# Taking the inverse roots of a fused two-layer kernel's layer norms on GpSimd, by one power each, in a new hand-written order

## The chip, the cores and the metric

The kernel runs on all 8 NeuronCores of one Trainium2 chip. Each core computes two of the sixteen sequences and exchanges nothing with the others. The metric is the device time in microseconds of the slowest core, the median of the runs.

## The reference

All in float32: 16 sequences of 256 tokens with 128 channels. Two mixed layers, each a layer norm, an attention-like part and a feed-forward-like part on the same normalised input, with a residual.

```python
def _layernorm(x, eps=1e-05):
    return (x - x.mean(-1)) / sqrt(x.var(-1) + eps)

xn = _layernorm(x)
x  = x + fast_weights(xn) + L0_ffn(xn)
xn = _layernorm(x)
x  = x + L1_attn(xn) + L1_ffn(xn)

# fast_weights: q = l2_normalize(rms_norm(xn @ Wq)) per head, 4 heads;
#               out = W1 (silu(W0 q) * (W2 q)); one chunk, so the weight updates are never used
# L0_ffn: 2 layers of
#   q, k, v = split(shift_token(x) @ wqkv); q, k = l2norm(q) * qs, l2norm(k) * ks; rotary; 8 heads
#   x = x + local_attention(q, k, v) @ wo          # windows of 64, looking one window back
#   h = _layernorm(shift_token(x)) * lg + lb
#   a, g = split(h @ w1 + b1); x = x + (a * gelu(g)) @ w2 + b2
# L1_attn: softmax attention + attention on 4-token means + softmax over the 64 largest scores
# L1_ffn: router, top 2 of 8 experts; relu(x @ w1 + b1) @ w2 + b2, weighted sum
```

## The kernel before

Each core holds its two sequences as slots 0 and 1, each as two tiles of 128 tokens. All activations stay in SBUF; each slot owns four PSUM banks, `ps0` and `ps1`. The work of a slot is cut into beats, grouped in strands: `a` and `b` are the first layer and the second norm of slots 0 and 1 (`MAIN`), `f` the fast weights of both slots (it borrows `ps1`), `p` and `q` the second layer's attention, `m` and `n` its mixture of experts, `w` the splitting of weights into a high and a low part (`SPLITS`). `TURNS` holds, for each of the four compute engines, a string written out by hand: the order in which the engine takes the strands' next beats. Each engine runs its beats in just that order; what a beat needs from another engine it waits for by semaphore, and so holds up all that is queued behind it on its engine.

Ahead of their beats the engines have prologues. SP issues the loads: slot 0's `x`, the weights of q and k, slot 1's `x`, and the rest. ScalarE issues `ident` and `tables`. TensorE runs ten warming products on `ident`. GpSimd waits for `ident` and converts it, waits for `tables` and multiplies the rotary tables, waits for `small` and scales a bias, and issues the three loads that round weights to the high part (L385 to L387).

A layer norm happens four times in each slot: at the beats `start`/`turn_x` (the first norm), `ln`/`ln_out` in each of the two inner layers, and `x1`/`y` (the second outer norm). The steps of each: VectorE takes statistics and writes the variance plus 1e-5 into `vareps`, two columns, one for each tile (`moments`, L659). ScalarE waits for it in `ln_root_of` and takes exp(-0.5 ln v) by two activations into `rstd` (`rsqrt`, L455 and L457). VectorE waits for `rstd_ready` in `normalise`, refines the root by one Newton step of three small instructions (L645, L626, L647), and scales the two tiles (L667) into `xn`, or into `yn`, which lies in the buffer of `tables`. TensorE transposes them. The l2 norms of q and k and the norms of `f` use the same `rsqrt` and `newton`.

At `turn_x` ScalarE copies the transposed slot into `hT` (two parts, L470 and L471) and `xT` (L472). The first products of q and k (`qk`) read `hT`; ScalarE squares them (L496) and copies q (L499). The first beat of `f` on TensorE needs `xT` of both slots, and slot 1's `qk` waits until `f` has left `ps1`. The copy of slot 1's first rotated q and k (`turn`, L512) waits until all of `wqkv1` has been split, since it overwrites it.

Of the kernel before, what the change touches and what calls it, by code (L numbers as in the profile page):

```python
# [10 lines left out]
ALU = mybir.AluOpType  # L11
# [3 lines left out]
P = 128  # L15
# [3 lines left out]
TILES = S // P  # L19
NT = SLOTS * TILES  # L20
NH, DH, DHID = 4, 32, 64
DEPTH, HEADS, DIM_HEAD, WINDOW = 2, 8, 64, 64
# [24 lines left out]
def layer_beats(l):  # L47
# [31 lines left out]
           "m": (0, MIXTURE), "n": (1, MIXTURE), "w": (0, SPLITS)}  # L79

TURNS = {
    "PE": "aaabbfaaaaaaaaaafffaaffbaabbbbbbaaaaaaaaaabbabbababaabbaaabbaaaabbaabbbbbbbaabababbaabbbaabbbbaabbaaaaaabbababbbabbaaabbabbabbbbpbpmmmmmbmmbmmmbbbmmmmbmbmqqmmmnnnnmmmnnnmnnnnmmmnnnmnnnnnmmmnnnnmnqqqqqqqqqqqqnnppppppppppppmmmnnnnnqqqqppppnpqpnnqmnabmnwwwwwwwwwwwwwww",
    "DVE": "aabbaaffaaaafaaaafffaaaaabbaaaaabbaaabbbbaaaabbbbaaabbbaaaabbbbbabbbaaabbbbaabbaabaaabbbbbaaaaaaaabbbbbaaaabbbbbaaaaabbbbbbbbaammmbbbbppppmmmmpbbmmbbbmmmmppbbnnnmmmmqqqqqmmmmqnnnnppnnpqnnnnqmmmmqqnnnnnnnnqqqpppmmmmnnnnppppqqqqnnnnnnnnmmmmpppqqqmmmnnnwwwwwwwwwwwwwww",
    "Activation": "aaabbfaafaaaaaafaafaabaaaabbaaaaaaabbbbabbabbaabbaababbbaabbaaaabbbbbaabbaabbaabbabaaabbaabbaaaaabbbbabbaabbbabbbaaabbaabbbbbmbppbmmmmbbmmmmmbbbmbmmmmbnqqmmmmnnnnmmmmnnnnnnmmmnnnnppppppppppmnnnnqqqqqqqqqqnnnnmmmmqqqqppppnnnnnnnppmmmqqpqnnnnabffpqmmnnwwwwwwwwwwwwwww",
    "Pool": "aaaaaaaaaaaawwwwwwwwwwbbbbbbbbaaaaaaaaaaaaaaaaabbbbaaaaaaaaaaaaabbbbbbbbbbbbbbbbbwwbbbbbbbbbbbbbaaaaaaaaaaaaaaaaawwwaaaaabbbbbbbbbbbbbbbbbbbbbbpppppppppppqppppqqqqqqqqqqqqqqaabbffffffpppppqqqqqmmmmmmmmmmmmmmmmmmmmmmmmmmmmmmmmmmmmnnnnnnnnnnnnnnnnnnnnnnnnnnnnnnnnnnnn",
}


# [8 lines left out]
def build(nc, x_d, out_d, w):  # L97
    ctx = ExitStack()
    with ctx:
        def sb(name, shape, dt=F32):  # L100
            return ctx.enter_context(nc.sbuf_tensor(name, shape, dt))
# [51 lines left out]
        rstd = sb("rstd", [P, NT])  # L153
        vareps = sb("vareps", [P, NT])
        newt = sb("newt", [P, NT, 16])
        ln_root = sb("ln_root", [P, 1])
        fw_n = sb("fw_n", [P, NT + NT * NH])
        fw_r = sb("fw_r", [P, NT + NT * NH])
        fw_t = sb("fw_t", [P, NT + NT * NH])
# [186 lines left out]
        def _(pool):  # L346
            n_link = 0

            def link(ins):

                nonlocal n_link
                n_link += 1
                ins.then_inc(pool_link, 1)
                pool.wait_ge(pool_link, n_link)
# [31 lines left out]
            nc.gpsimd.dma_start(wqkv1_hi[:], w["wqkv"][1]).then_inc(loaded["wqkv1_hi"], 16)  # L386
            nc.gpsimd.dma_start(m_w1_hi[:], w["m_w1"]).then_inc(loaded["m_w1_hi"], 16)  # L387

            def beat(s, name, a, t):
                j = TILES * s + t  # L390
                if name == "split_qkv":
                    pool.wait_ge(loaded["wqkv1"], 16)
                    pool.wait_ge(loaded["wqkv1_hi"], 16)
                    n = slice(INNER * t, INNER * (t + 1))
                    split_weight(wqkv1_hi[:, n], wqkv1_lo[:, n], wqkv1[:, n])
                if name == "split_w1":
                    pool.wait_ge(loaded["w1"], 16)
                    pool.wait_ge(loaded["w1_hi"], 16)
                    n = slice(HALF * t, HALF * (t + 1))
                    split_weight(w1_hi[:, a, n], w1_lo[:, a, n], w1[:, a, n])  # L400
                if name == "split_up":
                    pool.wait_ge(loaded["m_w1"], 16)
                    pool.wait_ge(loaded["m_w1_hi"], 16)
                    split_weight(m_w1_hi[:, a], m_w1_lo[:, a], m_w1[:, a])
                if name == "ln_out":
                    pool.wait_ge(gs["hnT_ready"][s], a + 1)
                    nc.gpsimd.tensor_tensor(x_lo[:, s, AT:], hnT[:, s], x_hi[:, s, AT:].bitcast(F32), ALU.subtract
                                            ).then_inc(gs["lo_ready"][s], 1)
                if name == "y":
                    pool.wait_ge(g["yT_ready"], s + 1)  # L410
                    link(nc.gpsimd.tensor_copy(x_hi[:, s, AT:], yT[:, s]))
                    nc.gpsimd.tensor_tensor(x_lo[:, s, AT:], yT[:, s], x_hi[:, s, AT:].bitcast(F32), ALU.subtract
                                            ).then_inc(gs["lo_ready"][s], 1)
                if name == "norm" and t == 0:
                    pool.wait_ge(tab_ready, a + 1)
                    pool.wait_ge(gs["qc_ready"][s], a + 1)

                    pool.wait_ge(gs["qkn_ready"][s], unit(a, t))
                    sin_part(a, s, t, 0)
                if name == "rot":  # L420
                    pool.wait_ge(gs["qn_ready"][s], unit(a, t))
                    if t == 1:
                        sin_part(a, s, t, 0)
                    sin_part(a, s, t, 1).then_inc(gs["r_ready"][s], 1)
                if name == "scores":
                    pool.wait_ge(gs["raw_ready"][s], t + 1)
                    pool.nop(nofuse=True)
                    if t == 1:
                        nc.gpsimd.tensor_copy(csc[j][:, 0:P], raw[j][:, 0:P])
                    nc.gpsimd.tensor_tensor(csc[j][:, tok(t)], raw[j][:, tok(t)], causal, ALU.add).then_inc(gs["cm_ready"][s], 1)  # L430
                if name == "sparse":

                    j = TILES * s + a
                    pool.wait_ge(gs["top_ready"][s], a + 1)
                    link(nc.gpsimd.tensor_tensor(wrk[j], wrk[j], raw[j][:, 0:S], ALU.subtract))
                    pool.nop(nofuse=True)
                    link(nc.gpsimd.tensor_scalar(wrk[j], wrk[j], 0.0, None, ALU.is_lt))
                    nc.gpsimd.tensor_tensor(wrk[j], wrk[j], raw[j][:, 0:S], ALU.mult).then_inc(gs["sp_ready"][s], 1)
# [5 lines left out]
        def _(act):  # L444
# [6 lines left out]
            def rsqrt(out, x, scale, bias, ready):  # L451

                nonlocal n_link
                n_link += 1
                nc.scalar.activation(out, x, ACT.Ln, scale=scale).then_inc(act_link, 1)  # L455
                act.wait_ge(act_link, n_link)
                nc.scalar.activation(out, out, ACT.Exp, scale=-0.5, bias=bias).then_inc(ready, 1)  # L457

            def ln_root_of(s, k):
                act.wait_ge(gs["var_ready"][s], k + 1)  # L460
                js = slice(TILES * s, TILES * (s + 1))
                rsqrt(rstd[:, js], vareps[:, js], 1.0, 0.0, gs["rstd_ready"][s])

            def beat(s, name, a, t):
                j, bank = TILES * s + t, ps[s]
                if name == "start":
                    ln_root_of(s, 0)
                if name == "turn_x":
                    act.wait_ge(g["xnT_done"], s + 1)
                    nc.scalar.copy(hT[0:64, s, 0:S], bank[0:64, 0, 0:S])  # L470
# [63 lines left out]
                if name == "wo":  # L534
                    act.wait_ge(gs["mlp_product"][s], product(a, "x1T"))
                    nc.scalar.copy(hT[0:64, s, 0:S], stream(s)[0:64]).then_inc(gs["h2_ready"][s], 1)
                if name == "ln":
                    ln_root_of(s, 1 + a)
                if name == "ln_out":
                    act.wait_ge(loaded["small"], 16)  # L540
                    act.wait_ge(gs["mlp_product"][s], product(a, "hnT"))
# [13 lines left out]
                if name == "down" and a < DEPTH - 1:  # L555
                    act.wait_ge(gs["mlp_product"][s], product(a, "x2T"))
                    nc.scalar.activation(x_hi[0:64, s, 0:S], stream(s)[0:64], ACT.Identity, bias=b2[0:64, a:a + 1]
                                         ).then_inc(gs["hi_ready"][s], 1)
                if name == "x1":
                    ln_root_of(s, 1 + DEPTH)  # L560
                if name == "y":
                    act.wait_ge(g["yTp_done"], s + 1)
                    nc.scalar.copy(yT[:, s, :], bank[:, MISC, 0:S]).then_inc(g["yT_ready"], 1)
# [45 lines left out]
        def _(dve):  # L609
# [11 lines left out]
            def link(ins):  # L621

                dve.wait_ge(dve_link, linked(ins))
# [10 lines left out]
            nc.vector.memset(third[:, 0:2], 1.0 / 3.0)  # L634
            nc.vector.memset(third[:, 2:3], 1.0 / (3.0 * COMP))
            nc.vector.memset(v[:, :, :, :, DIM_HEAD:].rearrange("p s t h n -> p (s t h) n"), 1.0)
            nc.vector.memset(ln_root[:], 0.5 * math.log(LN_SCALE)).then_inc(memsets_done, 1)

            dve.wait_ge(memsets_done, 1)
# [3 lines left out]
            def newton(y, x, t):  # L643

                link(nc.vector.scalar_tensor_tensor(t, y, -0.5, y, ALU.mult, ALU.mult))  # L645
                link(vt(t, t, x, ALU.mult))
                return nc.vector.scalar_tensor_tensor(y, t, 1.5, y, ALU.add, ALU.mult)  # L647
# [12 lines left out]

            def normalise(s, k, src, dst, ready):
                dve.wait_ge(gs["rstd_ready"][s], k + 1)
                r = slice(TILES * s, TILES * (s + 1))
                link(newton(rstd[:, r], vareps[:, r], newt[:, r, 0]))
                for t in tiles:
                    j = TILES * s + t
                    last = nc.vector.tensor_scalar(dst[:, j], src(t), meanvar[:, j, 0:1], rstd[:, j:j + 1],  # L667
                                                   ALU.subtract, ALU.mult)
                last.then_inc(ready, 1)
# [642 lines left out]
```

## Time and profile before

| | |
|---|---|
| median of 3 runs | 217.32 us (216.24 to 217.84) |
| the profiled execution's own time | 216.76 us |
| its span on the slowest core (6), first to last instruction | 215.0 us (the eight cores: 211.7 to 215.0) |
| busy: TensorE, VectorE, ScalarE, GpSimd | 86%, 65%, 58%, 29% |
| mean granted TensorE clock, core 6 and median of the dies | 0.976, 0.984 and 0.984 |

The profile is of one execution. Times in it count from the core's first instruction. The profiled execution's own time exceeds its slowest span by what lies around the instructions. Where no core is named, a row is of core 6, the slowest.

### The profile page before, as it was taken

What the parts mean: (1) busy time and instruction counts of PE and PEld (TensorE: products, weight loads), DVE (VectorE), ACT (ScalarE), POOL (GpSimd) and SP (SyncE); (2) the same over time, 40 slices, a digit from 0 to 9 for tenths busy, and PEclk for the clock granted to TensorE, in tenths of its full rate; (3) what the DMA queues carried; (4) which work ended last, traced back from release to release, by engine and by line L of the source; (5) the groups of instructions that cost most, each with busy time, mean ns of one, the idle gap of its engine ahead of it and who ended that gap; (6) DMA issues with size and microseconds to landing.
All of it is one profiled execution on the core that took longest, in us unless ns stands there. A gap on an engine that the chain in (4) does not pass through costs nothing.

```text
span 215.0 us, 4220 instructions; the slowest of 8 cores (211.7 to 215.0 us)
## 1 busy us (share of the span) xinstructions
PE 184.4 (86%) x1564; PEld 154.6 (72%) x1564; DVE 140.0 (65%) x439; ACT 124.2 (58%) x279; POOL 62.3 (29%) x73
## 2 busy tenths in 40 slices
PE   3748598976989987799988797888999999999994
PEld 3624378555667865687766596767999999999994
DVE  2346957477765776647896344668769999944632
ACT  3246355673478765677863666358835663859550
POOL 0453269932040053240316610101003005660000
PEclk9997889999999999999999969999999999999999
DMA  5999999000200002000000039000000000000001
GB/s 98 317 281 353 313 356 280 12 3 0 49 3 0 0 3 50 0 3 0 6 0 0 3 95 327 21 0 2 3 2 0 3 0 2 3 0 3 0 0 49
DMA packets 5394, 14.19 MB, mean 66 GB/s; under 512 B 461, under 2 KB 3327, under 8 KB 4991
## 3 DMA queue, kind: packets, MB, share of 16 engines
q1 hardware_dynamic: 4655, 9.76, 15.0%
q0 software_dynamic: 432, 3.58, 4.8%
q10 hardware_dynamic: 288, 0.59, 1.4%
q8 instruction: 12, 0.20, 0.4%
q14 instruction: 7, 0.06, 0.1%
HBM read 12.60 MB, written 0.26 MB: 60 GB/s over the span
## 4 chain that ended last, share of the span: by engine, by line
PE 68%; DVE 15%; ACT 12%; issue 3%; DMA 1%; DVEq 0%; ACTq 0%
PE ps L914 58%; PE ps L921 5%; PE ps L917 5%; ACT bufC L529 3%; DVE bufB L626 2%; DVE ge L801 2%; DVE xn L667 2%; ACT bufA L496 1%; DMA ident<-in_ident 1%; DVE stats L653 1%; DVE qk_n L747 1%; ACT bufB L517 1%; ACT ge L552 1%; ACT bufB L499 1%; DVE newt L626 1%
## 5 line engine op out<-in xcount | busy, mean ns | idle before, releaser
L378 POOL TENSOR_TENSOR bufA<-bufB,tab_sin 128x512 f32<-128x512 f32 x16 | 23.1, 1457 | 47.8 <-DVE qk_n L748 24.5
L914 PE MATMUL ps<-m_w,qkT 128*128 128x128 f32 x256 | 31.2, 276 | 0.0
L586 ACT ACTIVATE qkT<-ps,small 128x256 f32<-128x256 f32 x64 | 25.4, 474 | 9.5 <-PE ps L914 9.4
L914 PEld LDWEIGHTS ps<-m_w,qkT 128*128 128x128 f32 x256 | 29.8, 192 | 0.2 <-ACT qkT L586 0.2
L914 PE MATMUL ps<-x_hi,m_w_hi 128*128 128x256 f32 x64 | 20.1, 314 | 0.0
L914 PE MATMUL ps<-x_hi,m_w_lo 128*128 128x256 f32 x64 | 18.0, 281 | 0.0
L914 PE MATMUL ps<-x_lo,m_w_hi 128*128 128x256 f32 x64 | 17.9, 280 | 0.0
L771 DVE TENSOR_REDUCE ssq<-ps 128x8 f32<-128x1024 f32 x8 | 9.8, 1220 | 11.8 <-PE ps L914 11.8
L917 PE MATMUL ps<-ident,bufB 128*128 128x128 f32 x104 | 14.9, 278 | 1.3 <-DVE bufB L626 1.3
L914 PEld LDWEIGHTS ps<-qkT 64*128 64x128 f32 (+1 forms) x256 | 12.2, 161 | 5.3 <-issue 3.4
L914 PE MATMUL ps<-qkT 64*64 64x64 f32 (+2 forms) x256 | 15.5, 271 | 0.0
L914 PE MATMUL ps<-wqkv,hT 128*128 128x512 f32 x24 | 12.0, 624 | 3.1 <-ACT xT L472 1.3
L863 DVE SCALAR_TENSOR_TENSOR fast<-ps,comb,fast 128x128 f32<-128x128 f32 x32 | 9.5, 342 | 7.6 <-PE ps L914 7.6
L917 PEld LDWEIGHTS ps<-ident,bufB 128*128 128x128 f32 x104 | 11.6, 142 | 3.3 <-DVE bufB L626 2.1
L626 DVE TENSOR_TENSOR bufB<-ps,ssq 128x512 f32<-128x512 f32 (+1 forms) x16 | 13.2, 825 | 0.6
L496 ACT ACTIVATE bufA<-ps 128x1024 f32<-128x1024 f32 x8 | 8.1, 1018 | 9.3 <-PE ps L914 9.3
L631 DVE MATCH_REPLACE8 bufB<-top,bufB 128x256 f32<-128x256 f32 x32 | 12.8, 407 | 0.2 <-issue 0.2
L914 PEld LDWEIGHTS ps<-x_hi,m_w_hi 128*128 128x128 f32 x64 | 12.1, 189 | 0.3
L914 PEld LDWEIGHTS ps<-x_hi,m_w_lo 128*128 128x128 f32 x64 | 12.1, 189 | 0.2
L914 PEld LDWEIGHTS ps<-x_lo,m_w_hi 128*128 128x128 f32 x64 | 12.1, 189 | 0.0
L631 DVE MAX8 top<-bufB 128x8 f32<-128x256 f32 x32 | 11.9, 410 | 0.0
L521 ACT ACTIVATE bufB<-ps,ssq,q_factor 128x128 f32<-128x128 f32 x32 | 11.5, 468 | 0.0
(205 smaller groups left out, 428.6 us busy)
## 6 DMA issues: line engine op xcount, KB each, us to landing
m_w<-in_m_w SPq DMA_DIRECT2D x2, 2048.0 KB, 18.2
m_w_hi<-in_m_w POOLq DMA_DIRECT2D x1, 2048.0 KB, 23.1
vmix<-v SPq DMA_DIRECT2D x8, 130.0 KB, 6.2
qkT<-in_wqkv SPq DMA_DIRECT2D x1, 768.0 KB, 20.5
wqkv_hi<-in_wqkv POOLq DMA_DIRECT2D x1, 768.0 KB, 18.0
bufC<-in_w SPq DMA_DIRECT2D x1, 684.0 KB, 13.0
w_hi<-in_w POOLq DMA_DIRECT2D x1, 684.0 KB, 14.0
tables<-in_tables ACTq DMA_DIRECT2D x1, 512.0 KB, 7.3
```

The costliest lines, as they stand in the source:

```text
L378: return nc.gpsimd.tensor_tensor(bufA[:, j, hs].rearrange("p h (a n) -> p h a n", a=2), halves[:, :, ::-1], tab, ALU.mult)
L496: nc.scalar.activation(bufA[:, j].rearrange("p (a h) n -> p a (h n)", a=2), bank[:, 2 * t:2 * t + 2, :], ACT.Square).then_inc(gs["qk_sq"][ ...
L521: last = nc.scalar.activation(bufB[:, j].rearrange("p a b -> p (a b)")[:, h * P:(h + 1) * P], bank[:, 2 * t + h // 4, P * (h % 4):P * (h % ...
L529: nc.scalar.copy(bufC[:, j].rearrange("p (a h) n -> p a (h n)", a=2), bank[:, 2 * t:2 * t + 2, :]).then_inc(gs["pT_ready"][s], 1)
L586: last = nc.scalar.activation(hbuf[:, s, a % 2, 2 * t + i, :], bank[:, 1 - t, S * i:S * (i + 1)], ACT.Relu, bias=m_b1[:, a, 2 * t + i:2 * ...
L626: return nc.vector.tensor_tensor(out, a, b, op)
L631: return op(*args, **kw)
L771: link(nc.vector.tensor_reduce(ssq[:, j, 8:16], sim, AX_X, ALU.max))
L863: last = nc.vector.scalar_tensor_tensor(y_out[:, u], bank[:, EXPERT_OUT, tok(i)], comb[:, u, a:a + 1], y_out[:, u], ALU.mult, ALU.add)
L914: return nc.tensor.matmul(out, a, b, start=start, stop=stop, skip_group_check=shared)
L917: return nc.tensor.transpose(out, a, ident[:])
L921: return nc.tensor.matmul(out, a, ident[:], start=start, stop=stop, is_transpose=True, skip_group_check=shared)
```

## The change

`ln_root_of` moves from ScalarE's program to GpSimd's, and becomes one `tensor_tensor` with the operation power: `vareps` to the power of a new two-column tile `root` that VectorE fills with -0.5 at the start. The three beats that called it on ScalarE (`start`, `ln`, `x1`) now call it on GpSimd, at the place of those beats in GpSimd's string. `normalise` on VectorE loses the Newton step and uses the root as it comes. GpSimd first waits for the memsets; its prologue is otherwise untouched. The other uses of `rsqrt` and `newton` stay. All four strings of `TURNS` are new.

```diff
     "DVE":
-    "aabbaaffaaaafaaaafffaaaaabbaaaaabbaaabbbbaaaabbbbaaabbbaaaabbbbb...
+    "baabaaffaaaafaaaaffaafaaabbbbaaaaaaaabbbbaaaabbaabbabbbaaaaabbbbb...
     "Pool":
-    "aaaaaaaaaaaawwwwwwwwwwbbbbbbbbaaaaaaaaaaaaaaaaabbbbaaaaaaaaaaaaabb...
+    "baaaaaaaaaaaawwwwwbbbbbbbwwaaaaaaaaaaaaaaaaabbbbwwaaaaaaaaaaaaabbb...
...
+        root = sb("root", [P, TILES])
...
         @block.gpsimd
+            pool.wait_ge(memsets_done, 1)
...
             nc.gpsimd.dma_start(m_w1_hi[:], w["m_w1"]).then_inc(loaded["m_w1_hi"], 16)
 
+            def ln_root_of(s, k):
+                pool.wait_ge(gs["var_ready"][s], k + 1)
+                js = slice(TILES * s, TILES * (s + 1))
+                nc.gpsimd.tensor_tensor(rstd[:, js], vareps[:, js], root[:], ALU.pow).then_inc(gs["rstd_ready"][s], 1)
+
             def beat(s, name, a, t):
                 j = TILES * s + t
+                if name == "start":
+                    ln_root_of(s, 0)
+                if name == "ln":
+                    ln_root_of(s, 1 + a)
+                if name == "x1":
+                    ln_root_of(s, 1 + DEPTH)
...
         @block.scalar
-            def ln_root_of(s, k):
-                act.wait_ge(gs["var_ready"][s], k + 1)
-                js = slice(TILES * s, TILES * (s + 1))
-                rsqrt(rstd[:, js], vareps[:, js], 1.0, 0.0, gs["rstd_ready"][s])
-
...
         @block.vector
+            nc.vector.memset(root[:], -0.5)
...
             def normalise(s, k, src, dst, ready):
                 dve.wait_ge(gs["rstd_ready"][s], k + 1)
-                r = slice(TILES * s, TILES * (s + 1))
-                link(newton(rstd[:, r], vareps[:, r], newt[:, r, 0]))
```

Written out with the beats that do something on the engine (strand, beat, layer, tile), the strings' first parts are, before and after:

```
GpSimd  before  a.norm 0 0, a.norm 0 1, a.rot 0 0, a.rot 0 1, four w1 splits, three wqkv splits, three up splits, b.norm 0 0, ... b.rot 0 0, a.ln_out 0, b.rot 0 1
GpSimd  after   b.start, a.start, a.norm 0 0, a.norm 0 1, a.rot 0 0, a.rot 0 1, four w1 splits, one wqkv split, b.norm 0 0, ... b.rot 0 0, two wqkv splits, a.ln 0, a.ln_out 0, b.rot 0 1, two up splits
VectorE before  a.start, a.turn_x, b.start, b.turn_x, a.norm 0 0, f.fw_norm, ...
VectorE after   b.start, a.start, a.turn_x, b.turn_x, a.norm 0 0, f.fw_norm, ...
ScalarE both    a.start, a.turn_x, a.qk 0 0, b.start, b.turn_x, f.fw_q, a.norm 0 0, a.qk 0 1, f.fw_norm, ...
TensorE before  a.turn_x, a.qk 0 0, b.turn_x, f.fw_q, a.qk 0 1, a.v 0 0, ...
TensorE after   a.turn_x, b.turn_x, a.qk 0 0, f.fw_q, a.qk 0 1, a.v 0 0, ...
```

Further on: GpSimd takes slot 1's `ln` of layer 0 right behind slot 0's `rot` of tile 1 in layer 1. At slot 0's last norm VectorE takes slot 1's `mean` between `x1` and `y`. In layer 1 TensorE takes slot 1's `turn` of tile 0 ahead of slot 0's `wo`, and of tile 1 ahead of slot 0's `ln_out`.

## Rows read from the trace of the kernel before

**Rows 1.** The page's first line and busy shares.
```profile
span 215.0 us, 4220 instructions; the slowest of 8 cores (211.7 to 215.0 us)
...
PE 184.4 (86%) x1564; PEld 154.6 (72%) x1564; DVE 140.0 (65%) x439; ACT 124.2 (58%) x279; POOL 62.3 (29%) x73
```
**Rows 2.** The chain that ended last, in order of time: start, us, what.
```profile
10.01 1.97 PE ps L914 x4
...
14.46 0.61 DVE xn L667 x2
...
16.46 0.38 ACT xT L472
```
**Rows 3.** Busy time by stretch: stretch, its length, busy us, clock, DMA.
```profile
37.40:160.00 122.60, 107.31 (x1005) 85.12 (x1006) 79.72 (x209) 77.11 (x148) 32.37 (x28) 0.99 0.09 26
160.00:215.00 55.00, 52.05 (x431) 50.55 (x429) 39.15 (x162) 30.55 (x91) 12.44 (x20) 1.00 0.02 6
```
**Rows 4.** GpSimd's instructions in order of time (start, us, ...), first 40 us.
```profile
8.58 0.72 POOL L361 TENSOR_TENSOR tab_cos<-tables 128x256 f32<-128x256 f32 x1 [4.61 <-DMA tables<-in_tables]
...
10.42 0.72 POOL L361 TENSOR_TENSOR tab_cos<-tables 128x256 f32<-128x256 f32 x1
...
14.18 0.23 POOL L371 TENSOR_SCALAR a_bqs<-small 128x1 f32<-128x1 f32 x1 [2.21 <-DMA small<-in_small]
...
15.78 0.55 POOL L387 DMA_DIRECT2D m_w_hi<-in_m_w  x1
...
28.67 3.53 POOL L378 TENSOR_TENSOR bufA<-bufB,tab_sin 128x512 f32<-128x512 f32 x2 [5.15 <-DVE bufB L626]
```
**Rows 5.** ScalarE's instructions in order of time, first 17 us.
```profile
1.67 1.28 ACT L447 ACT_TABLE_LOAD   x1 [1.67 <-PEq L1299]
4.97 0.20 ACT L455 ACTIVATE rstd<-vareps 128x2 f32<-128x2 f32 x1 [2.02 <-DVE vareps L659]
...
8.72 0.36 ACT L470 COPY hT<-ps 64x256 f32<-64x256 f32 x1 [3.31 <-PE ps L917]
...
9.49 0.37 ACT L472 COPY xT<-ps 128x256 f32<-128x256 f32 x1
...
12.92 0.58 ACT L499 COPY bufB<-ps 128x512 f32<-128x512 f32 x1
...
15.69 0.37 ACT L470 COPY hT<-ps 64x256 f32<-64x256 f32 x1 [1.85 <-PE ps L917]
```
**Rows 6.** TensorE's instructions in order of time: slot 1's first transposes.
```profile
15.12 0.54 PE L917 MATMUL ps<-ident,xn 128*128 128x128 f32 x2 [3.16 <-DVE xn L667]
```
**Rows 7.** The chain on core 0, in order of time.
```profile
9.96 3.46 PE ps L914 x4
...
18.06 0.38 ACT xT L472
```
**Rows 8.** Spans and mean granted TensorE clock of the cores.
```profile
core 0: 214.6 us, clock 0.984
```
**Rows 9.** VectorE's instructions in order of time, slot 0's first inner norm.
```profile
58.13 0.17 DVE L659 TENSOR_SCALAR vareps<-meanvar 128x2 f32<-128x2 f32 x1
...
59.40 0.73 DVE L667 TENSOR_SCALAR xn<-ps,meanvar,rstd 128x128 f32<-128x128 f32 x2
```
**Rows 10.** TensorE's waits by releaser: us in total, times, longest.
```profile
PE ps L921 <- DVE xn L667: 3.1, 4, 1.2
...
PE ps L917 <- DVE tables L667: 0.9, 1, 0.9
```
**Rows 11.** GpSimd and VectorE in order of time, slot 1's first inner norm.
```profile
84.05 2.50 POOL L378 TENSOR_TENSOR bufA<-bufB,tab_sin 128x512 f32<-128x512 f32 x2 [4.50 <-DVE bufB L626]
...
86.87 0.17 DVE L659 TENSOR_SCALAR vareps<-meanvar 128x2 f32<-128x2 f32 x1
```
**Rows 12.** GpSimd's splits of `wqkv1`, and ScalarE's first copy behind them.
```profile
35.66 3.71 POOL L382 TENSOR_TENSOR wqkv_lo<-qkT,wqkv_hi 128x512 fp32r<-128x512 f32 x3
...
59.43 1.01 ACT L512 COPY qkT<-ps 128x1024 f32<-128x1024 f32 x1 [0.66 <-PE ps L921]
```

More of the change, by code:

```diff
@@ L81 @@
 TURNS = {
[L82 to L85, printed above, removed]
+    "PE": "aabbafaaaaaaaaaafffaaffaabaabbaabbbbaabbaaaaabbababaabbabbaaaaaabbaabbbbbbbaabababbaabaabbbbbbaaaabbaaabbaabbabbabbaaabbabbabbbbpbpmmmmmbmmbmmmbbbmmmmbmbmmmqqmnnnnmnnnnnnmmnnnnmmmmnnnnnmppppppppppppnnnmnnnnnmmnnnmmqqqqqqqqqqqqmmnppppnnnqqqqpqpmqnabmnwwwwwwwwwwwwwww",
+    "DVE": "baabaaffaaaafaaaaffaafaaabbbbaaaaaaaabbbbaaaabbaabbabbbaaaaabbbbbbbbaaabbbbaaaabbbaaabbbbbaaaaaaaabbbbbaaaabbbbbaaaabbbbbabbbaammmbbbbppppmmmmpbbmmbbbpmmmmpbbnnnmmmmqqqpppnnnnnnmmmmqqnnnnqqqpppnnnnmmmmqqnnnnmmmmnnnnnnnnqqqppppqqqqmmmmpppnnnnqqqmmmnnnwwwwwwwwwwwwwww",
+    "Activation": "aaabbfaafaaaaaafaafaaabaaabbaaaaaaabbbbbbabbaaabbaababbbaabbaaaaaabbbbbbaabbbaabbabaaabbaabbbbbbaaaaabbabbaababbbbbaaaaabbbbbmbppmmmmbbbmmmmmmbbbbmmmbmnqqmmmnnnmnnnnnnnppppppppppmmmmnnnmmmnnnnmnppnnnnnnnmmmqqqqqqqqqqppnnnnqqqqmmmmppnqqnnnpqabffpqmmnnwwwwwwwwwwwwwww",
+    "Pool": "baaaaaaaaaaaawwwwwbbbbbbbwwaaaaaaaaaaaaaaaaabbbbwwaaaaaaaaaaaaabbbbbbbbbbbbbbbbbbbbbbbbbbbbbbaaaaaaaaaaaaaaaaawwwwwwaaaaabbbbbbbbbbbbbbbbbbbbbbpppppppppppqqqqqqqqqqqqqqqppppaabbffffffpppppqqqqqmmmmmmmmmmmmmmmmmmmmmmmmmmmmmmmmmmmmnnnnnnnnnnnnnnnnnnnnnnnnnnnnnnnnnnnn",
 }
@@ L457, in rsqrt @@
                 nc.scalar.activation(out, out, ACT.Exp, scale=-0.5, bias=bias).then_inc(ready, 1)
-            def ln_root_of(s, k):
-                act.wait_ge(gs["var_ready"][s], k + 1)
-                js = slice(TILES * s, TILES * (s + 1))
-                rsqrt(rstd[:, js], vareps[:, js], 1.0, 0.0, gs["rstd_ready"][s])
             def beat(s, name, a, t):
                 j, bank = TILES * s + t, ps[s]
-                if name == "start":
-                    ln_root_of(s, 0)
                 if name == "turn_x":
@@ L536, in beat @@
                     nc.scalar.copy(hT[0:64, s, 0:S], stream(s)[0:64]).then_inc(gs["h2_ready"][s], 1)
-                if name == "ln":
-                    ln_root_of(s, 1 + a)
                 if name == "ln_out":
@@ L558, in beat @@
                                          ).then_inc(gs["hi_ready"][s], 1)
-                if name == "x1":
-                    ln_root_of(s, 1 + DEPTH)
                 if name == "y":
```

## The prediction

> **What bounds the kernel now.** I read the page's head and busy shares first [rows 1]: TensorE is busy for 86% of a 215.0 us span, VectorE, ScalarE and GpSimd for much less. That says where a shared throughput limit would lie, but not where the time goes in a stretch in which every engine waits for one chain. So next comes the chain that ended last, in order of time [rows 2]. Its first stretch is a relay: slot 0's first products (10.01), ScalarE's passes over them, slot 1's normalisation (14.46) and ScalarE's last copy of slot 1's transposed input (16.46 to 16.84). The fast weights strand, and through the shared banks of `ps1` all of slot 1, begin only there. Third, the busy time by stretch [rows 3]: from 37.4 to 160 us TensorE is busy for 107.3 of 122.6 us, and for 52.0 of the last 55.0. So a layer norm made shorter can win only what TensorE idles there, 15.3 us in all for every cause, and next to nothing at the end. Before 37 us nothing covers a delay of the head of the chain.
>
> The change touches eight layer norm roots: two at the start, six later.
>
> **Part 1: the two roots at the start move behind GpSimd's prologue.** In the profile ScalarE takes slot 0's first root at 4.97 [rows 5]. GpSimd's program puts its beats last. Ahead of them it waits for `tables` (8.58), for `small` (14.18), and issues three DMAs, the last from 15.78 to 16.33 [rows 4]. The diff leaves those in place, so neither first root can begin before 16.33, though slot 0's variance is there near 4.9. GpSimd's new order takes slot 1 first and then slot 0, while VectorE normalises slot 0 first: slot 0 pays for two roots.
>
> What one power on 128x2 costs, no row shows. The cheapest GpSimd row is 0.23 us for one element per partition [rows 4], the dearest elementwise one 3.53 for two, or 1.77 each, for 512 products per partition; a root would then cost as much as 256 products. Nothing lets it cost less than the fixed 0.23. I take 0.6: a power must cost many products, yet the count is two, so it lies nearer to the short row. The ends 0.23 and 1.8 are kept. The Trainium skill (GPSIMD Engine Reference, section 3.1) puts GpSimd's elementwise work at about twice VectorE's time; by it, an estimate, a root would be twice the 0.17 of VectorE's small step on the same 128x2 [rows 9], and the sum below would end some 1.6 us lower. No row here shows a power, so I don't build on it.
>
> From 16.33: two roots 1.2, with the handover 17.55; normalising 0.61 [rows 2], 18.16; the two transposes 0.04 + 0.54 [rows 6], 18.75; ScalarE's three copies, as from 8.72 to 9.86 [rows 5], 19.9; after the same 0.15 as before, slot 0's four products at 20.05. These took 1.97 on the profiled core and 3.46 on core 0 [rows 2, 7]. TensorE will by then have idled from its warming products to 18.2, where before it idled for little more than ScalarE's three copies. What decides between the two durations I can't read from these rows; after the longer idle I take the slow one, and keep the short one as the low end. That gives 23.5. ScalarE's square and copy took 1.50, to 13.50 [rows 5], so 25.05, and slot 1's three copies follow in its queue, 15.69 to 16.84, so 1.15: 26.2. Before, that point was 16.84. **Cost: 9.4 us** on this core, 7.9 with quick products. Core 0, which already had the slow ones, had the point at 18.44 [rows 7], so there it is 7.8. After it, core 0 needed 214.6 - 18.44 = 196.2 us and the profiled core 198.2 [rows 1, 8]; by both, the span without anything else would be 26.2 + 197.2 = 223.4.
>
> Beats of all engines behind this point stand in nearly the same order as before, up to the first attention, so the delay is carried along and not absorbed. The DMAs are not what comes last: the weights' splits, which do wait for loads, end at 35.66 + 3.71 = 39.4, and the first copy that needs the last of them ran at 59.43 [rows 12]. With GpSimd's own work 8 us later and two of those splits moved behind slot 1's rotation, they end near 61.5, while that copy moves to 67: hidden, with 5 us in hand.
>
> **Part 2: the six later roots get shorter.** From the end of `vareps` (58.13 + 0.17) to the normalisation (59.40) is 1.10 us [rows 9]: two ScalarE passes, three small VectorE steps and four handovers. In their place stands one root and two handovers, 0.66: 0.44 less. Five of the six hold TensorE up: it idled for 3.1 us in four waits on `xn` and 0.9 in one on `tables` (the buffer of `yn`) [rows 10], 4.0 in all, so the cut finds idle time to come out of; slot 1's last norm has other products beside it. At slot 0's last norm the new VectorE order puts slot 1's `mean` (0.9 us) between variance and normalisation, so that one gains only 0.2. Sum 0.44 x 4 + 0.2 = 2.0, less where another wait follows close behind: **gain 1.8 us**. With a root at 0.23 it would be 3.4 (then bound by that idle time), at 1.8 a loss of 3.8, since 1.8 + 0.06 exceeds 1.10 by 0.76 in each of five.
>
> Does GpSimd's queue hold a root up? Slot 1's root of layer 0 stands behind slot 0's second rotation, which ran from 84.05 to 86.55, and its variance ended at 87.04 [rows 11]: half a microsecond in hand. What waits behind a root on GpSimd are splits and rotations with slack. No cost, but with the first half microsecond of any speed-up used up there.
>
> **Part 3: freed engines and the new order.** VectorE loses 24 instructions of about 0.17 [rows 9] and ScalarE 16 of 0.20 [rows 5]. Apart from the places already counted that is cover, not chain. The new memset of `root` runs beside the wait for `ident`: nothing. The rest of the order moves beats against each other within the 15.3 us that TensorE idles between 37.4 and 160 [rows 3]; for one, slot 1's `turn` goes ahead of slot 0's `wo` and `ln_out` in layer 1, which fills a wait. No row can price an order. I take a gain of 1.0, with ends of 3 gained and 2 lost.
>
> **The sum.** Span 223.4 - 1.8 - 1.0 = 220.6. The profiled execution took 216.76 for a span of 215.0, so 1.8 lie around it: 222.4. Its own time is 0.6 below the median of the runs, 217.32, so I put the median at 222.5, some 2.4% slower. What a measurement of this kernel can tell from no change is about 1%.
>
> **The rivals.**
> *A cheap root, quick products and a good order* (0.15). Root 0.23: the start costs 0.75 less, so with quick products 7.1; 3.4 gained at the norms, 2 by the order: 1.7 net, about 218.8. For it: the profiled core had the quick products [rows 2]. Against: the longer idle ahead of them.
> *A dear root* (0.10). At 1.8 us the start costs 2.4 more and the norms lose 3.8 instead of gaining 1.8: 222.5 + 8.0 = 230.5. It turns from gain to loss at the norms where a root exceeds 1.04 us.
> *The first power alone is dear* (0.04). ScalarE has such a one-time cost, 1.28 us for a table load [rows 5]; the same on GpSimd, ahead of the first root, gives 223.8. Against: GpSimd's first product of 128x256 took 0.72, and so did the second [rows 4]. The Trainium skill (GPSIMD Engine Reference, section 2.1) gives some 6 us for the first call of a freshly loaded kernel; by that, an estimate, it would be 228.5. The trace shows no such cost at the first product.
> *The late start is absorbed, and the kernel is faster* (0.05). It decides by whether slot 1's first rotated q and k wait for the split weights rather than for slot 0: then the start costs nothing from 39.4 us on, and 1.8 + 1.0 gained give 214.5. Against: the 20 us between 39.4 and 59.43 [rows 12].
> *The relief isn't one* (inside the forecast's range): the norms gain nothing because transposes and products of the other slot fill the waits anyway; 224.3.
>
> **How the numbers follow.** The forecast has the remaining 0.66, between 219.5 and 226. For eight in ten the range takes in most of the cheap case and the near part of the dear ones: 218.6 to 227. Faster by over 1% (below 215.1): 0.05. Within 1% (up to 219.5): 0.15. Slower: 0.80.
>
> **What would show it.** In the profile after: GpSimd's first TENSOR_TENSOR on `rstd` at 16.3, an idle TensorE from its warming products to 18.2, the second slot's `xT` copy ending near 26 on most cores; from `vareps` to `xn` 0.66 us instead of 1.10; the stretches behind 37 us otherwise alike but shifted by about 8. The prediction is wrong if that shift shrinks on the way (then a load or a split bound the middle), if a root takes over a microsecond, or if TensorE's idle time behind the start changes by more than 3 us, which would be the order's doing.

## The result, and the profile after

The changed kernel takes 229.13 us (median of 4 runs, 228.05 to 241.87) against 216.79 for the kernel before. The highest run fell in a disturbed state of a die, so the ratio and the comparisons below go by the other three, whose median is 228.46. The ratio is 1.055 with a 95% interval of 1.047 to 1.063. That is 11.7 to 11.9 us slower, where 5.2 over the median of the first runs were forecast (222.5; range 218.6 to 227.0). The sign and the first mechanism were right, the size was not: the time lies above the range.

The page's first line and busy shares, to compare with [rows 1]:

```profile
span 226.6 us, 4190 instructions; the slowest of 8 cores (223.2 to 226.6 us)
...
PE 185.8 (82%) x1564; PEld 154.9 (68%) x1564; DVE 135.6 (60%) x416; ACT 120.8 (53%) x263; POOL 68.2 (30%) x81
```

TensorE's busy time has grown by 1.4 us, from 184.4 to 185.8, and the span by 11.6: some 10 of these are waiting. TensorE's waits by releaser say where (us in total, times, longest):

```profile
PE ps L919 <- DVE xn L669: 9.3, 1, 9.3
PE ps L916 <- DMA vmix<-v: 6.7, 1, 6.7
...
PE ps L923 <- DVE xn L669: 2.3, 3, 0.9
...
PE ps L919 <- DVE tables L669: 0.6, 1, 0.6
```

The first is the late start. The third and fourth answer to [rows 10]: 4.0 us in five waits for a normalised tile have become 2.9 in four. The second has no row before on core 6, where TensorE never waited for `vmix`; on cores 0, 3 and 4 of the same profile it waited for 0.3 to 0.6 us. So the kernel before had next to nothing in hand there. This wait is what the prediction lacks.

The chain that ended last, at its head (start, us, what), beside [rows 2]:

```profile
13.76 0.23 POOL a_bqs L374
...
15.41 0.53 POOL m_w_hi L390
15.94 1.43 POOL rstd L395 x2
17.39 0.61 DVE xn L669 x2
...
18.05 0.70 PE ps L919 x2
...
19.60 0.38 ACT xT L479
...
20.12 3.76 PE ps L916 x4
...
26.07 0.38 ACT xT L479
```

Both first roots begin when GpSimd's prologue ends, at 15.94, the two take 1.43, slot 0's products take the slow 3.76, and slot 1's `xT` is there at 26.45 instead of 16.84.

Further on in the same chain stands the piece that is new:

```profile
128.25 7.46 POOL m_w_lo L385 x6
135.72 0.02 issue
135.73 0.34 SPq L308
...
136.17 0.46 SPq L333
136.63 0.04 issue
136.68 10.11 DMA vmix<-v
```

And on TensorE in order of time (start, us, instruction, the idle time before it):

```profile
139.74 0.44 PE L919 MATMUL ps<-ident,tables 128*128 128x128 f32 x2 [0.65 <-DVE tables L669]
146.92 0.34 PE L916 MATMUL ps<-vmix,bufC 128*64 128x65 f32 x1 [6.74 <-DMA vmix<-v]
```

In the kernel before, the same steps (GpSimd's last three splits, SyncE's issues, TensorE's first product of `vmix`):

```profile
120.88 3.72 POOL L382 TENSOR_TENSOR m_w_lo<-m_w,m_w_hi 128x512 fp32r<-128x512 f32 x3
...
124.63 0.34 SPq L307 DMA_DIRECT2D m_w<-in_m_w  x1
125.06 2.21 SPq L332 DMA_DIRECT2D vmix<-v  x2
...
136.86 0.27 PE L914 MATMUL ps<-vmix,bufC 128*64 128x65 f32 x1
```

Read the chain backwards. TensorE waits for two small transfers of `vmix` (130 KB each) until 146.92. SyncE issues them behind the load of `m_w2` (2048 KB), and that load behind a wait for the last of all weight splits. GpSimd's new order puts six of these splits behind slot 0's `ln_out` of layer 1, where three stood, so they end at 135.7. In the kernel before the same load was issued at 124.63, and TensorE came to `vmix` at 136.9 without a wait. The issue is 11.1 us later, and two things make it so: the splits begin 7.4 us later (128.25 for 120.88), most of it the late start, and three more of them take another 3.7.

How the delay stands at each norm, from the starts of `vareps` (before, after, difference): slot 0 of layer 0 58.13, 64.80, 6.7; slot 1 of layer 0 86.87, 93.21, 6.3; slot 0 of layer 1 116.61, 123.11, 6.5; slot 0's last norm 134.44, 137.91, 3.5; then, behind the wait, slot 1 of layer 1 145.90, 158.28, 12.4; slot 1's last norm 158.16, 170.12, 12.0. The start's 9.6 us had shrunk to 3.5 when the wait for `vmix` more than tripled it.

### The profile page after: what moved, and what is told of

The parts are those of the page before. It is cut to its first block, busy times and chain, and to the rows that moved or that the text cites. A ratio compares the mean times of both kernels' runs of the same rounds, so it can differ in the third digit from the quotient of the medians.

```text
span 226.6 us, 4190 instructions; the slowest of 8 cores (223.2 to 226.6 us)
## 1 busy us (share of the span) xinstructions
PE 185.8 (82%) x1564; PEld 154.9 (68%) x1564; DVE 135.6 (60%) x416; ACT 120.8 (53%) x263; POOL 68.2 (30%) x81
## 4 chain that ended last, share of the span: by engine, by line
PE 59%; ACT 11%; DMA 9%; DVE 8%; POOL 6%; issue 4%; SPq 1%; DVEq 0%; POOLq 0%; ACTq 0%
PE ps L916 52%; DMA small<-in_small 4%; DMA vmix<-v 4%; PE ps L919 4%; PE ps L923 3%; POOL m_w_lo L385 3%; ACT bufC L536 3%; ACT bufA L503 2%; POOL rstd L395 2%; ACT bufB L524 1%; DVE ge L803 1%; DVE xn L669 1%; SPq L308 1%; DVE stats L657 1%; DVE bufB L629 1%
## 5 line engine op out<-in xcount | busy, mean ns | idle before, releaser
L589 ACT ACTIVATE qkT<-ps,small 128x256 f32<-128x256 f32 x64 | 26.0, 474 | 14.6 <-PE ps L916 14.6
L916 PE MATMUL ps<-wqkv,hT 128*128 128x512 f32 x24 | 15.8, 796 | 0.9 <-ACT xT L479 0.9
L395 POOL TENSOR_TENSOR rstd<-vareps,root 128x2 f32<-128x2 f32 x8 | 5.6, 706 | 34.4 <-DVE vareps L663 34.4
L749 DVE TENSOR_REDUCE qk_n<-bufA 128x16 f32<-128x1024 f32 x8 | 9.7, 1216 | 7.6 <-ACT bufA L503 7.3
L519 ACT COPY qkT<-ps 128x1024 f32<-128x1024 f32 x8 | 8.1, 1016 | 10.9 <-PE ps L923 10.8
```

Source lines behind the costliest of these rows:

```text
L395: nc.gpsimd.tensor_tensor(rstd[:, js], vareps[:, js], root[:], ALU.pow).then_inc(gs["rstd_ready"][s], 1)
L519: nc.scalar.copy(qkT[:, s, :, tok(t)], bank[:, 2 * t:2 * t + 2, :].rearrange("p a (b n) -> p (a b) n", n=P)).then_inc(gs["qkT_ready"][s], 1)
L589: last = nc.scalar.activation(hbuf[:, s, a % 2, 2 * t + i, :], bank[:, 1 - t, S * i:S * (i + 1)], ACT.Relu, bias=m_b1[:, a, 2 * t + i:2 * ...
L749: link(nc.vector.tensor_reduce(qk_n[:, j], bufA[:, j], AX_X, ALU.add))
L916: return nc.tensor.matmul(out, a, b, start=start, stop=stop, skip_group_check=shared)
```

## The experiments

The first theory: the late start, and SyncE's queue, are two faults that add up, and what is left of the change is a gain. Its rivals: the new order itself costs the rest; the next wait takes the place of the one that is taken away; the late start is absorbed. Times are medians, ratios are to the kernel before on the same chip.

**1. `vmix` ahead of `m_w2`, nothing else.**

```diff
             mix_values(1, 0)
+            mix_values(1, 1)
             sp.wait_ge(weights_split, len(SPLITS))
             load("m_w2", m_w2[:], w["m_w2"])
-            mix_values(1, 1)
```


> The changed kernel, with slot 1's second pair of small vmix transfers issued ahead of SyncE's wait for the split weights and of the 2 MB load of m_w2, which they stood behind. Theory (queue): moving the last six splits behind slot 0's ln_out moved the load and the vmix transfers too, and TensorE's 6.7 us wait for vmix is most of what I had not counted. Then that wait goes, and the time is 221 to 223 us (229.1 less 6.7 and what the lower clock after it cost). Rival (next wait): the experts' weights m_w2, released by the same splits, hold TensorE up a little later, and the time stays above 226. Rival (order): the new order itself costs the 6 us, the wait for vmix only covers it, and again it stays above 226.

221.67 us, ratio 1.022 (1.019 to 1.026): 6.8 us less than the changed kernel (7.0 by the ratios). TensorE's wait for `vmix` is gone from its list, and none took its place, though `m_w2` itself is issued as late as in the changed kernel (136.87; there 135.73). SyncE's issues on the slowest core:

```profile
116.66 1.92 SPq L333 DMA_DIRECT2D vmix<-v  x2
136.87 0.34 SPq L308 DMA_DIRECT2D m_w<-in_m_w  x1
```

So it was the small transfers' place in the queue, not the weights. Both rivals fall. The edit moves them ahead of the wait and of the load at once; either alone was not run. Behind the wait but ahead of the load they would be issued by 136.2 and, with the 2.2 us that the quickest of this kernel's eight `vmix` transfers took, be there near 138.4, before TensorE came at 140.2: an estimate by which the load ahead of them is needed for the wait, as much as the late splits. The time is also within a microsecond of the forecast's 222.5, which had no such wait.

**2. First roots back on ScalarE.** With the new first turns of TensorE and VectorE this would deadlock (slot 1's root would stand behind slot 0's products, and these behind slot 1's transposes), so these first turns are as before.

```diff
-    "PE": "aabba...
+    "PE": "aaabb...
...
-    "DVE": "baab...
+    "DVE": "aabb...
...
         @block.gpsimd
-                if name == "start":
-                    ln_root_of(s, 0)
...
         @block.scalar
+                if name == "start":
+                    first_root_of(s)      # wait for var_ready, then rsqrt as before
...
         @block.vector     # normalise
+                if k == 0:
+                    link(newton(rstd[:, r], vareps[:, r], newt[:, r, 0]))
```


> The changed kernel, with the first root of each slot back on ScalarE with the Newton step, and with the first five turns of TensorE and the first four of VectorE as before (the new ones would deadlock with it). The six later roots stay on GpSimd, the late splits too. Theory: the late start goes (slot 1's xT copy ends near 17 instead of 26), of which some 6.5 us still stood at the end of the first inner layer; the wait for vmix stays at 6 to 7 us, since the splits come with slot 0. So 221 to 223 us. Rival (the late start is absorbed): within 1.5 us of the changed kernel's 229. Rival (clock): the late start also cost through the lower clock that followed it, and 219 or less.

219.52 us, ratio 1.014 (1.006 to 1.022): 8.9 less than the changed kernel. The wait for `vmix` is still there, 5.1 us. The expectation was 221 to 223; the start costs more than what had survived of it at the inner norms. Why shows in experiment 3.

**3. Both mendings together.**


> Both edits of the two kernels before it together: first roots on ScalarE, vmix ahead of m_w2; six later roots on GpSimd and the rest of the new order stay. Theory: what is left of the change is its gain, 1.8 us from six shorter norms and about 1 from the order: 213 to 215.5 us. Rival (the relief is no relief): 216 to 218, as before the change.

211.77 us, ratio 0.977 (0.973 to 0.981), faster than was expected; once more, on another occasion, beside experiment 9:


> The kernel with both mendings once more, on the same chip as the one with the early roots, so that the two can be compared: 211 to 212.5 us, 2.0 to 2.5% less than the kernel before.

212.28 us, ratio 0.980 (0.977 to 0.984). The runs add up: from 216.6 of the kernel before, 4.8 less with both mended; the late start adds 221.67 - 211.77 = 9.9, the late `vmix` 219.52 - 211.77 = 7.8; together 229.5, where the changed kernel took 228.5. (By the ratios: 0.977 + 0.045 + 0.037 = 1.059, inside the 1.047 to 1.063 of the changed kernel.) So the two faults are independent as far as these intervals can tell. The late start did not shrink on its way, as the list of norms seemed to say. Experiments 1 and 3 differ in the start alone: as means of the eight cores slot 1's `xT` is 9.4 us later, and the six later `vareps` are later by 8.9, 8.9, 8.9, 9.0, 9.0 and 9.0. What the changed kernel wins by its norms and its order in that stretch hid this.

**4. The order without the move.** The kernel before with the four new strings (first turns of TensorE and VectorE as before); all roots on ScalarE with Newton.


> The kernel before with the four new strings of turns (but for the first turns of TensorE and VectorE, which stay as before, or it would deadlock). All roots on ScalarE with Newton. Theory (queue): the late splits alone bring the wait for vmix, 5 to 7 us on TensorE; without it the order is within 1 us of nothing: 221 to 224 us. Rival (the norms' move is at fault, not the order): 215.5 to 218.

234.47 us, ratio 1.079 (1.072 to 1.087): slower than the changed kernel, and far above both expectations. It isn't the wait for `vmix`, of which core 3, whose rows these are, has none, and the slowest core 1.5 us. VectorE's waits for the root on core 3:

```profile
DVE newt L645 <- ACT rstd L457: 15.5, 8, 3.8
```

In the kernel before that wait was 6.3 us in 8 (core 6). TensorE's waits for a normalised tile grew with it, from 4.0 us to 14.1 on core 3, where the whole span is 13.3 longer than on core 3 of the kernel before (226.0 for 212.7). The new string of ScalarE has other slots' copies and the experts' `up` ahead of its `ln` beats, which in the changed kernel are empty. ScalarE in order of time at slot 1's norm of layer 1:

```profile
153.13 1.63 ACT L586 ACTIVATE qkT<-ps,small 128x256 f32<-128x256 f32 x4 [0.28 <-PE ps L914]
154.65 0.34 ACT L579 COPY combT<-ps 8x256 f32<-8x256 f32 x1
154.90 0.20 ACT L455 ACTIVATE rstd<-vareps 128x2 f32<-128x2 f32 x1
```

The order can't be priced apart from the move that it was made for. My reasons for the expectation were wrong: I had looked at what TensorE and VectorE would find, not at what stands ahead of the root.

**5. Late splits in the kernel before.** One string: six of the splits of the experts' weights behind slot 0's `ln_out` of layer 1.

```diff
-    "Pool": "...wwwwwwwwwwbbbbbbbb... ...bbbwwbbb... ...aaawwwaaaaabbb...
+    "Pool": "...wwwwwwwwwbbbbbbbb...  ...bbbbbb...   ...aaawwwwwwaaaaabbb...
```


> The kernel before with one edit of GpSimd's turns: six of the eight splits of the experts' weights stand together behind slot 0's ln_out of the second inner layer, where three stood; nothing else of the new order. Theory (queue): the splits end near 128.5 instead of 124.6 us, the load of m_w2 and the vmix transfers behind it start that much later, and TensorE, which reached them at 136.9 without a wait, now waits 2 to 4 us for vmix: 218.5 to 221 us. Rival (it needs the other engines' new order as well): no wait and 216 to 217.5.

222.56 us, ratio 1.026 (1.021 to 1.032), 5.9 us slower. The load of `m_w2` is issued at 128.72, and the wait appears:

```profile
140.00 0.34 PE L914 MATMUL ps<-vmix,bufC 128*64 128x65 f32 x1 [4.14 <-DMA vmix<-v]
```

The mechanism needs nothing else of the change. The expectation of 218.5 to 221 was too low: the wait is 4.1 us on the slowest core (1.0 to 3.7 on the seven others), the cost 5.9. In the stretches behind it (stretch, length, busy us and instructions by engine, then the granted clock and the DMAs) the clock fell to a mean of 0.63 and 0.78:

```profile
138.00:143.00 5.00, 3.00 (x35) 2.73 (x36) 0.93 (x3) 0.00 (x0) 0.00 (x0) 0.63 0.18 40
143.00:150.00 7.00, 6.67 (x31) 5.50 (x29) 3.60 (x21) 2.44 (x6) 0.00 (x0) 0.78 0.00 0
```

In the kernel before, both stretches from 137 to 149 have 1.00. A mean between the two levels, 1.2 and 2.4 GHz, is a stretch with both. In the changed kernel the first four microseconds after the wait ran at the lower one:

```profile
147.00:151.00 4.00, 4.00 (x38) 3.52 (x39) 1.23 (x3) 0.00 (x0) 0.00 (x0) 0.50 0.01 4
```

So to a long wait of TensorE comes what the products at the lower clock lose. That is a reason for 5.9 from 4.1; that nothing else is in the difference isn't shown. Core 3's span is as long, 220.6, with a wait of 2.7 us, but it was 3.1 us late before the wait already (slot 0's last norm at 134.80, for 131.75 on core 3 of the kernel before).

**6. The six later roots alone.** The kernel before, its own order, `ln` and `x1` roots as one power on GpSimd without Newton.


> The kernel before with only the six later roots as one power on GpSimd, at the place of those beats in GpSimd's old turns, no Newton step there; the first two stay on ScalarE; order untouched. Theory: 0.35 us less from variance to normalisation (0.69 for the power instead of the 0.6 that I took), four or five times on the chain: 1.3 to 2 us gained, 215 to 215.7 if the runs before are at 216.8. Rival (hidden): less than 0.5 us gained. Rival (GpSimd's queue): where rotations stand ahead of the root it starts late, and it is slower by up to 1 us.

215.54 us, ratio 0.994 (0.991 to 0.997): 1.2 us less (0.6 to 1.9). The rival "hidden" falls.

**7. The two first roots alone.** The kernel before, `start` roots of both slots at slot 0's beat on GpSimd, behind its prologue.


> The kernel before with only the two first roots on GpSimd behind its prologue, slot 0 first; order of the other engines untouched, later roots on ScalarE with Newton. Theory: slot 1's xT copy ends near 25.5 instead of 16.8 us; about 6.5 to 8.5 of these 9 us are left at the end: 223 to 225.5 us. Rival (absorbed by loads or splits in the middle): below 220. Rival (the pure shift): 226.

225.22 us, ratio 1.038 (1.032 to 1.043): 8.2 us slower (7.0 to 9.3). Slot 1's `xT` copy ends at 26.16. As means of the eight cores it ends 8.5 us later than in the kernel before, the first inner norm is 7.9 later, and slot 1's last norm 8.6: the delay of the start arrives at the end, and no load or split in the middle absorbs it.

**8. Later roots and `vmix` first.**


> The kernel before with the six later roots on GpSimd and vmix issued ahead of m_w2. If the old order had no slack trouble there (TensorE never waited for vmix in it), this equals the kernel with the later roots alone within 0.5 us. If shorter norms make TensorE run into vmix, it is faster than that one by what TensorE waits there.

215.12 us, ratio 0.991 (0.987 to 0.994). The interval overlaps that of experiment 6: with early splits the place of `vmix` makes no difference that can be told. It isn't quite nothing on the cores, though: in experiment 6 TensorE waits 0.6 to 0.8 us for `vmix` on cores 3, 4 and 6, and here on none. Against experiment 3 the rest of the new order, used with its roots on GpSimd and with both faults mended, is worth 215.12 - 211.77 = 3.3 us on separate occasions; by the ratios 0.977 or 0.980 to 0.991, 1.1 to 1.4%. Most of it comes early: as means of the eight cores, the first inner norm begins at 55.3 in experiment 3 and at 57.3 in experiment 6, with slot 1's `xT` at the same 16.7 to 16.8. Which of the moved beats gains it isn't shown.

**9. The first roots on GpSimd, but early.** As both mendings, except that the first roots are powers too, put where GpSimd's prologue idles.

```diff
             nc.gpsimd.tensor_copy(identb[:], ident[:]).then_inc(identb_ready, 1)
+            ln_root_of(0, 0)
             pool.wait_ge(loaded["tables"], 16)
...
+            ln_root_of(1, 0)
             pool.wait_ge(loaded["small"], 16)
```


> The kernel with both mendings, but the two first roots also as powers on GpSimd, placed where its prologue idles: slot 0's ahead of the wait for tables, slot 1's ahead of the wait for small. No Newton step anywhere in a layer norm. Theory (it was the place in GpSimd's program, not GpSimd, that cost the start): slot 1's root no longer stands behind slot 0's square and copy on ScalarE; its xT copy ends 1.5 to 2 us earlier than with both mendings, and the kernel takes 209.5 to 210.8 us. Rival (the head is no longer what the time hangs on, or the loads of the weights come last): 211.3 to 212.3, as with both mendings. Rival (the power on GpSimd delays the rotary tables): above 212.5.

210.26 us, ratio 0.969 (0.965 to 0.973): 6.6 us less than the kernel before and the fastest of all. GpSimd in order of time:

```profile
5.03 0.72 POOL L366 TENSOR_TENSOR rstd<-vareps,root 128x2 f32<-128x2 f32 x1 [0.92 <-DVE vareps L664]
9.21 0.72 POOL L371 TENSOR_TENSOR tab_cos<-tables 128x256 f32<-128x256 f32 x1 [3.46 <-DMA tables<-in_tables]
...
12.56 0.70 POOL L366 TENSOR_TENSOR rstd<-vareps,root 128x2 f32<-128x2 f32 x1
13.95 0.25 POOL L382 TENSOR_SCALAR a_bqs<-small 128x1 f32<-128x1 f32 x1 [0.70 <-DMA small<-in_small]
```

Both roots fit into time in which GpSimd waited for loads. Slot 1's `xT` is there at 15.57, earlier than in the kernel before, since its root doesn't stand behind slot 0's square on ScalarE. The start was never dear because it was on GpSimd, but because of the line on which it stood.

**10. More warming products.** Experiment 1 with 30 instead of 10 products of `ident` ahead of TensorE's first transposes.


> The changed kernel with vmix ahead of m_w2, and 30 instead of 10 warming products of ident on TensorE ahead of its first transposes, which fill most of the idle time up to 18 us. Theory (of the 9.4 us that I put on the late start, 1.5 are slot 0's first products at the lower clock): these four products take 2 us again instead of 3.7, and the kernel takes 219.5 to 220.5 us, where without the products it took 221.7. Rival (the lower clock comes again later in any case): within 0.5 us of 221.7. Rival (the products are in the way): above 222.5.

221.07 us, ratio 1.022 (1.017 to 1.026), as in experiment 1. It tells nothing: the 20 more products took 4.8 us and not the 9 that I had reckoned from the first ten, so that TensorE idled for 6.2 us again:

```profile
3.60 9.40 PE L916 MATMUL ps<-ident 128*128 128x128 f32 x60 [3.60 <-DMA ident<-in_ident]
19.23 0.99 PE L919 MATMUL ps<-ident,xn 128*128 128x128 f32 x3 [6.23 <-DVE xn L669]
```

Slot 0's products took 3.77 us in both kernels. The clock rows of the kernel before and of the changed one, in the stretches with these products:

```profile
10.00:12.00 2.00, 1.95 (x4) 0.65 (x4) 1.03 (x5) 0.00 (x1) 1.97 (x5) 1.00 0.96 273
...
18.00:27.00 9.00, 6.31 (x14) 3.35 (x15) 2.49 (x5) 4.13 (x12) 0.44 (x1) 0.50 1.04 327
```

Where the products took 1.97 us the granted clock was 1.00, and where they took 3.76 it was 0.50, the lower level. But core 0 of the kernel before took 3.46 over them [rows 7] at a granted clock of 1.00, so these rows don't settle what decides, and the clock's share of the start stays open.

**11. What a power costs.** Powers and products on scratch tiles at the end of GpSimd's program, each waiting for the one before.


> The changed kernel, and at the end of GpSimd's program, beside other work, powers of 128x1, 128x2, 128x4, 128x16, 128x64 and 128x192 on scratch tiles, and products of 128x2 and 128x192, each behind a wait for the one before. What one power costs: if it is mostly a fixed start, 128x64 takes less than 2 us; if the 0.46 us by which 128x2 exceeds the fixed 0.23 is the price of two elements, 128x64 takes 15 us and 128x192 some 44 us.

From the groups of GpSimd (busy us, mean ns of one):

```profile
L462 POOL TENSOR_TENSOR pc<-pa,pb 128x192 f32<-128x192 f32 x1 | 31.0, 31007 | 0.1
L462 POOL TENSOR_TENSOR pc<-pa,pb 128x64 f32<-128x64 f32 x1 | 10.5, 10547 | 0.1
...
L462 POOL TENSOR_TENSOR pc<-pa,pb 128x2 f32<-128x2 f32 x1 | 0.7, 703 | 0.1
L464 POOL TENSOR_TENSOR pc<-pa,pb 128x192 f32<-128x192 f32 x1 | 0.6, 588 | 0.1
L462 POOL TENSOR_TENSOR pc<-pa,pb 128x1 f32<-128x1 f32 x1 | 0.6, 574 | 0.1
L464 POOL TENSOR_TENSOR pc<-pa,pb 128x2 f32<-128x2 f32 x1 | 0.2, 195 | 0.1
```

A power is a fixed 0.4 us and 0.16 us for each element of a partition: (31.0 - 10.5) / 128. A product of 128x192 takes 0.59. The expectation's second end charged the whole excess to the two elements and overstated the slope by some 50%, but the kind was right: on GpSimd a power is cheap only on very narrow tiles. The l2 norms of q and k have 128x16; a power of that size took 3.1 us in the same run.

## Why the prediction was right or wrong, point by point

**The start** (forecast 9.4 us on the profiled core, slow products and a root of 0.6; 8.4 in the sum, by the mean of two cores): right. The head of the chain came out step by step, 15.94 for 16.33, 26.45 for 26.2, and the price by itself was 8.2 (experiment 7) to 9.9 (experiments 1 and 3). The rival of a late start that is absorbed is refuted.

**The root** (0.6; ends 0.23 and 1.8): 0.69 to 0.70, and the first of all 0.78: the first two took 1.43 together. The one-time cost for a first call, for which the prediction quoted the Trainium skill (GPSIMD Engine Reference, section 2.1), doesn't appear for this power. For the factor of two between GpSimd and VectorE the prediction quoted the Trainium skill too (GPSIMD Engine Reference, section 3.1): a product of 128x2 took 0.195 us on GpSimd and small steps of VectorE 0.16 to 0.17, so on so narrow a tile the factor is 1.2, and a power is 3.6 times a product of its size.

**The norms** (1.8): 1.2, with an interval that holds 1.8. From the start of `vareps` to that of `xn` it is 0.97 us at slot 0's first inner norm (64.80 to 65.77) instead of 1.27 [rows 9]: 0.30 less, and not 0.44. Of the 0.14 that are missing the root has 0.09, the handovers the rest.

**The order** (1.0 gained; ends 3 gained and 2 lost): this is the step that failed. With the faults mended the order gained about 3, the good end; most of that lies before the first inner norm (experiment 8), where the prediction had called the order nearly the same, and not in the stretch behind 37 us where it looked for it. What the order lost, 7 to 8 us, lay far outside the 2 that it allowed, and it wasn't a matter of the compute engines' turns at all. The prediction said of GpSimd: "What waits behind a root on GpSimd are splits and rotations with slack." It followed the splits to one of the places that wait for them, the copy that overwrites `wqkv1`, and put 5 us in hand there; that copy did run 6.3 us after the last of its splits (65.72 for 59.42). Another such place is SyncE, whose wait for all 15 splits stands ahead of `m_w2` and of slot 1's `vmix`. The kernel's text has those four lines in a row, the diff shows the string with `wwwwww` where `www` stood, and the trace of before had the issue of `m_w2` at 124.63 right behind the last split. That a 2048 KB load stands ahead of what attention needs next was there to be read. The Trainium skill (DMA: Bandwidth & Descriptors, "Queues, rings and completion order") says that each DMA engine consumes a ring's descriptors in ring order; the 10.1 us to land of a `vmix` transfer behind the load, where the quickest of the kernel's eight takes 2.2, agree with it.

**The sum.** Without that wait: 221.7 measured, 222.5 forecast. That they lie so close is in part luck: the start cost up to 1.5 us more than the 8.4 in the sum, and norms and order together gained 4.8 (experiment 3) instead of 2.8. The changed kernel's excess over the forecast, 6.0 us, is the wait's 7 to 8 less what these two leave.

## What to carry to other kernels

When work moves later on an engine, list every wait on its semaphore, those of the DMA queues too, and then everything that stands behind each of these waits in its queue: here a 2 MB load with a loose deadline, held back by a wait, made TensorE stand for 6.7 us for two 130 KB transfers. Small transfers that a compute engine needs next belong ahead of a wait and of a bulk load that it doesn't need yet. And a move to an idle engine is worth what its new place in that engine's program lets it be: the same two roots cost 8 to 10 us behind a prologue and gained 2.0 (212.28 - 210.26) in its gaps.

## What the runs showed of the hardware that I had not expected

- A power on GpSimd costs 0.16 us for each element of a partition beyond a fixed 0.4, some 80 times what a further element of a product costs: (0.588 - 0.195) / 190 = 0.002 us.
- On `ident` 60 matmul instructions took 9.4 us, where the first 20 alone took 4.6 in the kernel before: the 40 that followed took half as long each, with a granted clock of 1.00 in both stretches.
- Waits of TensorE of 4 to 7 us in the middle of the kernel were followed by stretches at a granted clock of 0.50 to 0.78, where the undisturbed kernel has 1.00.
